# Small products of the identity ahead of TensorE's waits, and two banks claimed one by one

### What does this kernel compute?

```python
x = layernorm(x + L0_attn(x))            # grouped heads, rotary positions
x = layernorm(x + L0_xattn(x, ctx))      # 16 heads of 64: "cross0"
x = layernorm(x + L0_ffn(x))             # 8 experts of 512, top 1: "experts0"
x = layernorm(x + L1_attn(x))            # hierarchical attention by levels: "levels"
x = layernorm(x + L1_xattn(x, ctx, box)) # 16 heads, gated by boxes: "cross1"
x = layernorm(x + L1_ffn(x))             # 8 experts, top 2: "experts1"

# L1_attn, one level (16-wide blocks; queries, keys, values halved from level to level)
S = einsum('bnid,bnjd->bnij', q, k);  A = exp(S - max(S))
y = einsum('bnij,bnjd->bnid', A, v);  Ysum += y;  Asum += A.sum(-1)
out = Ysum / (Asum + EPS) @ w_out.T + b_out
```

### What was edited?

`keep_busy` sends n products of the identity's bytes, read as bfloat16, of 128 x 256 into a bank that nothing reads before it is overwritten. It is called at six places in the diff: twice in cross0 (8 and 10 products), once ahead of the first hidden product of experts0 (12), and three times in the levels (8, 8 and 6), 52 products in all. In two of the levels' places a wait for the near probabilities is put ahead. The levels' first value products claim bank 0, and bank 1 only after the scores that follow. experts0 and experts1 claim the banks of their second product ahead of the first.

```diff
--- before.py
+++ after.py
@@ -142,6 +142,12 @@
 
         v.wait_ge(sem, value)
         v.tensor_copy(self.dve_mark[:, :], self.eps_tile[:, 0:1])
+
+    def keep_busy(self, pe, bank, n):
+
+        halves = self.ident[:, :].bitcast(BF16)
+        for _ in range(n):
+            pe.matmul(bank[:, 0:256], halves[:, 0:128], halves[:, 0:256], start=True, stop=True)
 
     def take_banks(self, rank, **of):
 
@@ -1053,7 +1059,11 @@
                 if boxes and g == 1:
                     fold_value_bias()
             if g == 2 and older:
+                if not boxes and k == NB - 1:
+                    core.keep_busy(pe, core.bank[7], 10)
                 turn_x(b - 2)
+            if not boxes and (k, g) == (1, 0):
+                core.keep_busy(pe, bank_o, 8)
             if g == 3 and older:
                 tail.route(pe, b - 2)
             if now and g % 2 == 0:
@@ -1492,11 +1502,11 @@
                 if first:
                     pe.wait_ge(self.s_small, 16 * 3)
                     pe.wait_ge(self.s_w2, 16 * E * (layer + 1))
-                    claim(pe, before, 0, 1)
+                    claim(pe, before, 0, 1, *at_y)
+                    if not top2:
+                        core.keep_busy(pe, core.bank[at_y[0]], 12)
                 hidden(tile, e, i)
-                if first:
-                    claim(pe, before, *at_y)
-                else:
+                if not first:
                     values(i - 1)
                 if last:
                     values(i)
@@ -1955,9 +1965,10 @@
                     scores(k + 1, 0)
             else:
                 if k == 0:
-                    claim(pe, before, 0, 1)
+                    claim(pe, before, 0)
                     weigh_values(0, 0)
                     scores(1, 0)
+                    claim(pe, before, 1)
                     weigh_values(0, 1)
                 if more:
                     project(k + 1, 5)
@@ -1965,6 +1976,9 @@
                     coarse_scores(k + 1, 0)
                 if k == 0:
                     turn_in(2)
+                if k in (1, NB - 1):
+                    pe.wait_ge(s_near, 2 * k + 2)
+                    core.keep_busy(pe, bank_s[1], 8)
                 weigh_values(k, 2)
                 weigh_values(k, 3)
                 if more:
@@ -1972,6 +1986,7 @@
                 if more:
                     coarse_scores(k + 1, 1)
                 if not more:
+                    core.keep_busy(pe, bank_s[1], 6)
                     turn_context(k, 0)
         return quarter
```

### What does the profiler show before the change?

How to read it: one execution, slowest core, us unless ns; L and a number is a source line. 1 busy time by engine, 2 the same in 40 slices (tenths; PEclk the granted TensorE clock), 3 DMA queues, 4 the chain that set the end, 5 groups by cost and what they waited for, 6 DMA issues and landing times.

```text
span 404.5 us, 9322 instructions; the slowest of 8 cores (398.4 to 404.5 us)
## 1 busy us (share of the span) xinstructions
PE 356.9 (88%) x3627; PEld 311.3 (77%) x3627; DVE 287.7 (71%) x751; ACT 215.3 (53%) x573; POOL 64.8 (16%) x106
## 2 busy tenths in 40 slices
PE   6799988887779797999799898899998977999994
PEld 3356676675569796999799898788888867999994
DVE  3679657879557788977769989637677788435634
ACT  1577465675767275647714245345465564634541
POOL 0000210122004230312104042203020231000000
PEclk9999998999889999999859798879999999999999
DMA  7891000012700140000476000002940000000000
GB/s 191 275 228 29 2 0 2 0 54 64 177 2 1 27 132 1 2 2 4 175 245 157 3 2 3 1 2 59 242 103 15 2 3 0 2 2 2 14 2 13
DMA packets 20795, 22.62 MB, mean 56 GB/s; under 512 B 3216, under 2 KB 15760, under 8 KB 20752
## 3 DMA queue, kind: packets, MB, share of 16 engines
q1 hardware_dynamic: 20752, 22.03, 20.3%
HBM read 19.66 MB, written 2.36 MB: 54 GB/s over the span
## 4 chain that ended last, share of the span: by engine, by line
PE 60%; DVE 27%; ACT 6%; issue 5%; DMA 1%; POOL 0%; SPq 0%; POOLq 0%; DVEq 0%; ACTq 0%
PE bank L1483 12%; PE bank L936 5%; PE bank L981 4%; PE bank L960 3%; PE bank L1470 3%; ACT probs_mem L1251 3%; PE bank L1867 3%; PE bank L1471 3%; PE bank L1848 3%; PE bank L1472 3%; PE bank L1006 3%; PE bank L1017 2%; PE bank L991 2%; PE bank L570 2%; DVE levels_probsT L2097 2%
## 5 line engine op out<-in xcount | busy, mean ns | idle before, releaser
L1536 ACT ACTIVATE experts_hidden<-bank,experts_b 128x256 f32<-128x256 f32 x128 | 50.2, 476 | 30.3 <-PE bank L1472 29.8
L1483 PE MATMUL bank<-experts_w,experts_hidden 128*128 128x128 f32 x512 | 62.4, 276 | 1.7 <-DVE experts_acc L1627 1.5
L1483 PEld LDWEIGHTS bank<-experts_w,experts_hidden 128*128 128x128 f32 x512 | 59.5, 191 | 2.3 <-ACT experts_hidden L1536 2.2
L1627 DVE SCALAR_TENSOR_TENSOR experts_acc<-bank,experts_gates,experts_acc 128x128 f32<-128x128 f32 x64 | 19.5, 347 | 33.8 <-PE bank L1483 32.5
L1470 PE MATMUL bank<-experts_x_high,experts_w_high 128*128 128x256 f32 x128 | 38.4, 300 | 4.5 <-DVE experts_x_low L1546 2.6
L1237 ACT ACTIVATE ctx_mem<-bank 128x512 f32<-128x512 f32 x32 | 19.3, 604 | 34.9 <-PE bank L991 34.9
L1471 PE MATMUL bank<-experts_x_low,experts_w_high 128*128 128x256 f32 x128 | 35.7, 279 | 0.0
L1472 PE MATMUL bank<-experts_x_high,experts_w_low 128*128 128x256 f32 x128 | 35.7, 279 | 0.0
L1470 PEld LDWEIGHTS bank<-experts_x_high,experts_w_high 128*128 128x128 f32 x128 | 24.1, 188 | 6.1 <-issue 5.9
L1117 DVE TENSOR_REDUCE cross_top<-bank 128x4 f32<-128x512 f32 x32 | 20.5, 682 | 7.5 <-PE bank L960 7.4
L1249 ACT ACTIVATE probs_mem<-bank,cross_top 128x128 f32<-128x128 f32 x64 | 18.5, 392 | 13.1 <-DVE cross_top L1117 13.1
(11 more groups left out here) (257 smaller groups left out, 811.3 us busy)
## 6 DMA issues: line engine op xcount, KB each, us to landing
experts_w<-in_f_w SPq DMA_DIRECT2D x8, 512.0 KB, 6.8
experts_w<-in_f_w SPq DMA_DIRECT2D x16, 256.0 KB, 6.3
box_features<-late_mem SPq DMA_DIRECT2D x2, 1024.0 KB, 4.8
cross_feats<-box_features SPq DMA_DIRECT2D x16, 128.0 KB, 4.8
experts_b<-in_f_b SPq DMA_DIRECT2D x2, 512.0 KB, 8.3
att_wq<-in_x_wq SPq DMA_DIRECT2D x1, 512.0 KB, 9.0
att_wk<-in_x_wk SPq DMA_DIRECT2D x1, 512.0 KB, 9.8
att_wv<-in_x_wv SPq DMA_DIRECT2D x1, 512.0 KB, 10.5
```

The source lines that it names most:

```text
L1483: mm = pe.matmul(y_half(i)[:, t * D:(t + 1) * D], self.hid[:, i % 2, c, t * S:(t + 1) * S], self.w2[:, e, c, :], start=(c == 0), stop=(c = ...
L1536: act.activation(self.hid[:, i % 2, c, :], hidden_chunk(c), func, bias=self.b1[:, layer, e, c:c + 1]).then_inc(self.s_a, 1)
```

### What were the times without the change?

| what | before |
|---|---|
| median of 3 runs | 406.1 us (405.14 to 407.01) |
| profiled execution | 406.3 us |
| its span, slowest core (core 3) | 404.5 us; cores 398.4 to 404.5 |
| TensorE busy, matmuls | 356.9 us (88%) |
| VectorE, ScalarE, GpSimd busy | 287.7 us (71%), 215.3 us (53%), 64.8 us (16%) |
| mean granted TensorE clock, core 3 | 0.949; all cores 0.947 to 0.965 |
| VectorE busy in 216 to 220, 228 to 232, 248 to 252 us | 3.81, 3.90, 3.88 of 4 us |
| VectorE busy in 200 to 204, 204 to 208 us | 1.71, 2.58 of 4 us |
| start to start of the experts' 256-column products | 0.12 us |

### What was expected?

Where the change acts, the prediction took the kernel to be bound by TensorE, at half clock after idle stretches. Gains of 10.3 us less 2.3 for losses led to 398.0 us, range 392.0 to 403.5.

### Faster or slower?

About level: a run takes 0.49% less time than it did.

The changed kernel takes 404.0 us (median of 20 runs) against 406.55 us (20 runs beside it): ratio 0.9951, 95% interval 0.9927 to 0.9975, so about 2.0 us less. The medians are over all runs, while the ratios and intervals, here and in the experiments, leave out the executions that were slowed (one die at a lower clock than the other, or over 1.5% above the fastest; 2 of the 20 here). The forecast was 398.0 us with a range of 392.0 to 403.5: the direction was right, the size was four times too large.

What follows compares the result with a forecast made beforehand.

Steps and rivals of the forecast that it cites:

- the sum: Gains by place in cross0 and the levels' start, middle and end, together 10.3 us, before 2.3 us is taken off.
- That the clock would be held: Where the 52 added products fill TensorE's waits: they may bring the clock, otherwise 1.2 of 2.4 GHz after idle stretches.
- the way to 408 us: Rival: the clock falls anyway at other moments, half-speed products overrun waits and delay real work, giving 408 us; slower: 0.04.
- The terms for cross attention in the first layer (cross0): In cross0: two low stretches, costing 1.6 and 2.2 us with scores and transposes, were to go.
- cost almost nothing: At all places with added products: 0.7 to 1.4 us a place, mostly fitting into waits of 1.19 and 1.97 us.
- their start: Levels' first value products: the 1.98 us wait is filled, the low stretch behind goes; 4.2 of 5.7 us counted.
- the middle: Middle of the levels: VectorE is busy over 95% of the time, so a faster TensorE gives about 0.3 us.
- their end: Levels' end: VectorE and ScalarE idle half the time, TensorE full at 0.54 of its clock; gives 2 us.
- The deduction of 2.3 us for losses elsewhere: Taken off for clock falls that come all the same or elsewhere, and gains lost in later VectorE and ScalarE waits.

### Why the direction was right and the size was not

- **The main cause, which the sum left out.** The change also moves the claim of the experts' value banks ahead of their first hidden products, in both layers (a claim is TensorE's wait until the last user of a bank has freed it). The forecast had no term for that. In the experts of the second layer (experts1) those banks (3 and 5) are freed by VectorE's last gate of the cross attention before them (cross1). TensorE now stands idle for 4.59 us (0.89 before), the hidden products no longer run in the shadow of that wait, and the clock falls from 2.4 to 1.2 GHz in it. Between the transposes of x on either side the median core loses 4.3 of the 6.0 us that it led by. With that claim alone put back behind the hidden products the kernel took 399.51 us, 0.9809 of before (0.9749 to 0.987), where the changed kernel is at 0.9951. With that claim alone moved ahead in the old kernel it took 408.88 us, 1.0073 of before (1.004 to 1.0107). The Trainium skill, "PSUM — Partial Sum Buffer", section "Engine vs sequencer instructions", says that matmuls start and complete in program order; the trace agrees: VectorE had written the hidden products' input by 330.96 us (330.54 and 0.42 of work), and they started at 334.91 behind the claim.
- **More than half of it was the clock.** With 34 identity products in that wait the clock stayed at 1.00, and the loss in the trace fell from 4.3 to 1.6 us. So in the trace 1.6 us are order and 2.7 us clock. The time was 401.87 us, 0.9897 of before (0.9824 to 0.9969), about 2.2 us under the changed kernel's, but the two intervals overlap.
- **That the clock would be held was right.** Time at half clock went from 34.5 to 15.7 us a core. The Trainium skill, "TensorE: Matmul & The Clock Gate", section "Part 1: The HAM clock gate", gives the same two levels, set by how busy the array was of late; the trace agrees, with falls from 1.00 to 0.50 only after idle stretches at the places looked at. That falls would turn up elsewhere instead, which the forecast named as the way to 408 us, came true in part: at 79 to 93 us and at 215 to 222 us, as told below.
- **The terms for cross attention in the first layer (cross0) were too large: 3.8 us forecast for two stretches at half clock, about 1.5 measured** (the lead goes from -0.2 to 1.2 us). Three things were missed. The first low stretch, near 65 us, was read from core 3 and existed in only 3 of 8 cores, while the second, from about 106 us on, was in all. After the change a fall of 3.4 us turned up at 79 to 93 us in 5 of 8 cores, where none had it before. And the added products were held to cost almost nothing, but the 12 ahead of the first experts (experts0) do not lie in the 1.70 us wait that stood there before: they stand behind a claim that ends late in it. The first hidden product came 4.15 us after the projection's start and not 3.24 to 3.66, and the median core lost 0.7 us there.
- **The levels were forecast at 6.5 us and gave 4.8** (the lead goes from 1.2 to 6.0). Of the 6.5, 4.2 were for their start, where an idle wait of 1.98 us and a long low stretch were to go, 0.3 for the middle and 2.0 for their end, where TensorE was full at half clock. The start gave 5.0, with the clock now at 1.00 in 6 of 8 cores. Of these 2.1 went again before the first output, as TensorE ran into GpSimd's coarse keys, stood still in the middle of runs of small products (2.2 us in the median core against 1.1 before) and then fell to half clock in all 8 cores; most of that came back by the next output. The end gave nothing that the median core shows: the low stretches near 260 us are gone from all cores, but the lead is 6.0 us at the second output, at the third and in the cross attention behind (from the second to the third output the median core took 15.8 us before and 15.7 after). What holds the kernel there in their place was not looked into.
- **The split claim of banks 0 and 1 by itself brought nothing that can be timed:** 404.59 us, 0.9987 of before (0.996 to 1.0015), since the clock then fell at a later wait, in all 8 cores. The 52 identity products by themselves gave 401.92 us, 0.9874 (0.9824 to 0.9924). The forecast had put the larger part of the levels' gain on the claim.
- **The deduction of 2.3 us for losses elsewhere was too small for the traces.** The terms sum to 10.3 us, and 8.0 were forecast with the deduction. The lead ahead of the second layer's experts was 6.0 us. Without the moved claim 7.7 us were timed, which is near 8.0, but the interval reaches from about 5 to 10 us and the trace of that kernel shows 5.6: the nearness is in part luck. It still puts that kernel, at 399.51 us, inside the forecast's range, and the unpriced claim takes the changed kernel out of it.
- **What stays open.** How the gain divides between products and split claim is not settled: the two alone sum to 5.6 us timed and to about 5 in the traces, against 7.7 timed with both, and the intervals are 2 us wide and more on either side. Why TensorE stands still in the middle of those runs, and longer when it comes to them earlier, is not shown either.

### What carries over to other kernels?

A wait that is moved ahead of other work in one engine's list costs what used to run in its shadow, so every moved claim needs the time at which its bank is freed, for each phase that shares the code and not only for the one that the change is about. In this kernel a wait of 4.59 us cost 1.6 us by the work that it held up and 2.7 us by the lower clock behind it, and products that depend on nothing bought the second part back; they have to stand where the wait is, ahead of the claim that causes it and not behind it. A low stretch should be read from all cores before it is counted. And that it goes away is not yet a gain: at the levels' end it went, and the lead stayed as it was.

### What did the runs show of the hardware?

- An identity product of 128 x 256 in bfloat16 takes 0.27 us by itself but only about 0.11 us more in a row (34 in 3.88 us), and 8 of them at half clock took 1.89 us against 1.04 at full.
- The clock's falls move when the work does. At the levels' start all 8 cores fell for 13.6 us before; with only the split claim 6 of 8 still fell there, for 3.4 to 6.8 us, and 7 of 8 fell between 217 and 223 us for 6.8 to 13.7 us, the eighth at 235 us for 10.2.
- Cores with the same instructions and nearly the same waits fall differently: near 65 us 3 of 8 did, and 5 did not.
- TensorE can stand still in the middle of a run of small matmuls in which the program waits for nothing: for 0.5 to 3.8 us a core between 205 and 232 us in the changed kernel, for up to 2.4 before, and not at all in the same runs with the identity products alone (there core 4 stood still for 4.2 us in another run, at 207 to 211 us). What holds it there is not shown.
- In one trace, that of the kernel with the filled wait, cores 4 to 7 were granted 0.81 of the clock in four or five stretches of 3.9 to 13.0 us between 125 and 215 us, and cores 0 to 3 never. All other falls of the seven traces are to 0.50.
